# Two buffers for the expert layer's normed rows, and a quarter of the expert rows added by VectorE

## The edit

`hc` gets two buffers, taken in turn by batch, and `c_norm` waits for the dot products of the batch before the last. Half-groups 3, 7, 11 and 15 are no longer added by TensorE: VectorE adds their four rows one after the other straight into `xall`, and no diagonals are made for them. The counts of `rows_used` become one semaphore for each slot of the ring. All five order lists are new. `zeros` is taken from unused rows of `g_raw`, and `d_pT` shares its memory with `e_pT`.

```diff
+    BY_DVE = (3, 7, 11, 15)
+    BY_PE = tuple(j for j in range(HALVES) if j not in BY_DVE)
...
     ORDER["vector"] = [
...
-        ("c_dot13", -3), ("b_add", -2), ("c_dot14", -3), ("c_coef13", -3), ("e_probs", -4), ("c_stats", -2), ("c_coef14", -3), ("c_dot15", -3),
-        ("c_norm", -2), ("c_coef15", -3), ("b_norm", -1), ("a_k", 0), ("c_s0", -2), ("c_s1", -2), ("c_s2", -2), ("c_s3", -2),
+        ("c_dot11", -5), ("a_k", -2), ("c_coef10", -5), ("c_coef11", -5), ("b_norm", -3), ("add11", -5), ("c_s0", -4), ("c_s1", -4), ("c_s2", -4),
+        ("c_s3", -4), ("c_dot12", -5), ("a_z", -2), ("c_pair", -4), ("c_coef12", -5), ("c_dot13", -5), ("c_pick0", -4), ("b_g", -3), ("c_pick1", -4),
+        ("c_coef13", -5), ("c_dot14", -5), ("b_scan", -3), ("c_coef14", -5), ("c_weight", -4), ("c_dot15", -5), ("c_m0", -4), ("c_coef15", -5),
...
+        ("b_spread", -3), ("add7", -4), ("c_coef8", -4), ("b_add", -3), ("c_dot9", -4), ("c_stats", -3), ("c_coef9", -4), ("e_u", -5), ("c_norm", -3),
+        ("f_stats", -5), ("c_dot10", -4),
     ]
...
-        h_ad, h_be, hc = sb("h_ad", [P, TILES, D]), sb("h_be", [P, TILES, D]), sb("hc", [P, TILES, D])
-        norm_out = {"a": h_ad, "b": h_be, "c": hc, "d": h_ad, "e": h_be}
+        h_ad, h_be, hc = sb("h_ad", [P, TILES, D]), sb("h_be", [P, TILES, D]), sb("hc", [P, 2, TILES, D])
+
+        def norm_out(s, n):
+            return hc[:, n % 2, :, :] if s == "c" else (h_ad if s in "ad" else h_be)[:, :, :]
...
+        def used(n, j):
+
+            return rows_used[j % RH], HALVES // RH * n + j // RH + 1
...
-                    wait(pool, rows_used, HALVES * n + j - RH + 1)
+                    wait(pool, rows_used[j % RH], used(n, j)[1] - 1)
...
+            def c_up(j):
+                x_of = j // (HALVES // TILES)
+
+                def add_rows(n):
+                    x = xall[:, n, x_of, :]
+                    for k in range(HALF):
+                        last = V.scalar_tensor_tensor(x, rows[:, j % RH, k, D:2 * D], coef[:, j % 2, k:k + 1], x, ALU.mult, ALU.add)
+                        if k < HALF - 1:
+                            chain.link(last)
+                    last.then_inc(rows_used[j % RH], 1)
+                    dve.wait_ge(*used(n, j))
+                return add_rows
...
             def c_norm(n):
-                wait(dve, dotted, HALVES * n)
+                wait(dve, dotted, HALVES * (n - 1))
                 apply_c(n)
...
+            do.update({f"add{j}": c_up(j) for j in BY_DVE})
```

More of the change, by code:

```diff
@@ L59, in first_layers @@
     ORDER["tensor"] = [
[7 rows of a table removed]
-        ("d_hT", -4), ("e_u", -5), ("c_m7", -3),
[4 rows of a table added]
+        ("d_s", -5), ("a_o", -2), ("d_v", -5), ("c_up2", -4), ("d_pT", -5), ("b_m1", -3), ("d_o", -5), ("a_y", -2), ("b_qk0", -3), ("b_m2", -3),
+        ("b_qk1", -3), ("b_m3", -3), ("b_qk2", -3), ("e_hT", -5), ("c_up4", -4), ("e_q", -5), ("b_qk3", -3), ("e_s1", -5), ("e_s0", -5), ("a_hT", -1),
+        ("b_h0", -3), ("c_up5", -4), ("b_h1", -3), ("c_up6", -4), ("e_pT", -5), ("e_o", -5), ("e_y", -5), ("a_k", -1), ("e_u", -5),
@@ L68, in first_layers @@
     ]
     ORDER["scalar"] = [
[5 rows of a table removed]
-        ("e_v", -5), ("e_cT", -4), ("c_diag12", -4), ("e_exp", -5), ("c_tanh13", -4), ("c_diag13", -4), ("c_tanh14", -4), ("e_pT", -5), ("c_hT", -3),
-        ("c_diag14", -4), ("c_tanh15", -4), ("c_q0", -3), ("a_q", -1), ("c_q1", -3), ("c_diag15", -4), ("e_o", -5), ("b_cT", -2), ("b_hT", -2),
-        ("c_mtanh0", -3), ("b_ln", -2), ("a_v", -1), ("e_y", -5),
+        ("c_tanh9", -5), ("c_diag9", -5), ("c_hT", -4), ("a_q", -2), ("c_tanh10", -5), ("e_cT", -5), ("c_tanh11", -5), ("c_q1", -4), ("c_q0", -4),
@@ new lines, in first_layers @@
+        ("c_diag10", -5), ("c_tanh12", -5), ("b_hT", -3), ("b_cT", -3), ("c_tanh13", -5), ("e_v", -5), ("e_k", -5), ("a_exp", -2), ("c_diag12", -5),
+        ("b_ln", -3), ("c_diag13", -5), ("c_tanh14", -5), ("c_exp", -4), ("c_mtanh0", -4), ("c_diag14", -5), ("b_low", -3), ("c_tanh15", -5),
+        ("a_v", -2), ("c_tanh0", -4), ("c_mtanh1", -4), ("c_diag0", -4), ("d_hT", -5), ("c_tanh1", -4), ("b_m0", -3), ("c_diag1", -4),
+        ("c_tanh2", -4), ("d_q", -5), ("c_diag2", -4), ("c_tanh3", -4), ("d_exp", -5), ("d_v", -5), ("a_o", -2), ("d_pT", -5), ("b_m1", -3),
@@ L78, in first_layers @@
+        ("c_tanh4", -4), ("b_m2", -3), ("c_diag4", -4), ("c_tanh5", -4), ("b_m3", -3), ("e_q", -5), ("c_tanh6", -4), ("c_diag5", -4), ("c_diag6", -4),
+        ("c_tanh7", -4), ("e_exp", -5), ("e_pT", -5), ("a_hT", -1), ("c_tanh8", -4), ("e_o", -5), ("c_diag8", -4), ("e_y", -5),
     ]
     ORDER["vector"] = [
-        ("c_pair", -3), ("c_pick0", -3), ("c_pick1", -3), ("a_stats", 0), ("c_m0", -3), ("c_m1", -3), ("b_g", -2), ("c_add", -4), ("c_m2", -3),
-        ("c_m3", -3), ("d_stats", -4), ("c_dot0", -3), ("b_scan", -2), ("d_norm", -4), ("c_weight", -3), ("c_coef0", -3), ("c_dot1", -3), ("a_z", -1),
[8 rows of a table removed]
[6 rows of a table added]
@@ new lines, in first_layers @@
+        ("c_dot4", -4), ("d_o", -5), ("a_stats", 0), ("e_stats", -5), ("a_y", -2), ("c_coef4", -4), ("e_norm", -5), ("b_stats", -2), ("e_hT", -5),
+        ("c_dot5", -4), ("b_qk0", -3), ("b_qk1", -3), ("c_coef5", -4), ("b_qk2", -3), ("c_dot6", -4), ("b_qk3", -3), ("c_dot7", -4), ("e_s", -5),
+        ("c_coef6", -4), ("e_low", -5), ("b_h0", -3), ("b_h1", -3), ("e_probs", -5), ("c_coef7", -4), ("b_centre", -3), ("c_dot8", -4),
+        ("b_spread", -3), ("add7", -4), ("c_coef8", -4), ("b_add", -3), ("c_dot9", -4), ("c_stats", -3), ("c_coef9", -4), ("e_u", -5), ("c_norm", -3),
@@ L90, in first_layers @@
+        ("f_stats", -5), ("c_dot10", -4),
     ]
     ORDER["gpsimd"] = [
[3 rows of a table removed]
-        ("f_rstd", -6),
[3 rows of a table added]
+        ("f_rstd", -5),
     ]
     ORDER["sync"] = [
-        ("e_mask", -5), ("e_ctx", -5), ("b_ctx", -3),
+        ("b_ctx", -4), ("e_mask", -5), ("e_ctx", -4),
     ]
@@ L109, in first_layers @@
     BANKS = 7
-    TO_ACC = [f"c_up{i}" for i in range(HALVES)] + ["c_y0", "c_y1"]
+    TO_ACC = [f"c_up{i}" for i in BY_PE] + ["c_y0", "c_y1"]
     PS_EVENTS = [event for event in pieces("tensor") if event[0] not in TO_ACC]
@@ L144, in first_layers @@
         minus_half = sb("minus_half", [P, 8])
-        zeros = sb("zeros", [H4, SEQ])
-        h_ad, h_be, hc = sb("h_ad", [P, TILES, D]), sb("h_be", [P, TILES, D]), sb("hc", [P, TILES, D])
-        norm_out = {"a": h_ad, "b": h_be, "c": hc, "d": h_ad, "e": h_be}
+        h_ad, h_be, hc = sb("h_ad", [P, TILES, D]), sb("h_be", [P, TILES, D]), sb("hc", [P, 2, TILES, D])
+        def norm_out(s, n):
+            return hc[:, n % 2, :, :] if s == "c" else (h_ad if s in "ad" else h_be)[:, :, :]
         norm_bufs = {s: (sb("bn_" + s, [P, TILES, 6]), sb("mv_" + s, [P, TILES, 2]), sb("var_eps_" + s, [P, TILES]), sb("rstd_" + s, [P, TILES])) for s in "abcde"}
@@ L163, in first_layers @@
         g_raw = sb("g_raw", [36, SEQ])
+        zeros = g_raw[0:H4, :]
         gT = sb("gT", [P, 2, TILES, H4])
@@ L191, in first_layers @@
         mT = sb("mT", [P, MC, SEQ])
-        d_p, d_pT = sb("d_p", [P, 3 * P]), sb("d_pT", [P, 3 * P])
+        d_p = sb("d_p", [P, 3 * P])
         d_top, d_neg, d_sum, d_inv = (sb(x, [P, TILES]) for x in ("d_top", "d_neg", "d_sum", "d_inv"))
@@ L205, in first_layers @@
         e_pT = sb("e_pT", [P, TILES, H4, 4 * NB])
+        d_pT = e_pT[:, :, :, :].rearrange("p t g n -> p (t g n)")[:, 0:3 * P]
         e_o = sb("e_o", [P, 2 * 4 * NB])
@@ L225, in first_layers @@
         gathered = [sem(f"gathered{i}") for i in range(RH)]
-        rows_used = sem("rows_used")
+        rows_used = [sem(f"rows_used{i}") for i in range(RH)]
         dotted, tanhed, coef_ready, diag_made = sem("dotted"), sem("tanhed"), sem("coef_ready"), sem("diag_made")
@@ L242, in __init__, with diags @@
                 self.full = c + 1
+        def used(n, j):
+            return rows_used[j % RH], HALVES // RH * n + j // RH + 1
+        def diags(n, j):
+            return len(BY_PE) * n + sum(i <= j for i in BY_PE)
         def last_before(name, n, readers):
@@ L429, in normed_turn @@
             def normed_turn(s):
-                src = norm_out[s]
                 def hT(n):
                     pe.wait_ge(normed[s], n + 1)
-                    turn(s + "_hT", n, lambda t, k: src[:, t, k * P:(k + 1) * P])
+                    turn(s + "_hT", n, lambda t, k: norm_out(s, n)[:, t, k * P:(k + 1) * P])
                 return hT
@@ L593, in add_rows @@
                     wait(pe, c_added, n)
-                    pe.wait_ge(diag_made, HALVES * n + j + 1)
+                    pe.wait_ge(diag_made, diags(n, j))
                     for k in range(HALF):
-                        last = pe.matmul(acc[:, j // (HALVES // TILES), :], diag[:, j % 2, k, :], rows[:, j % RH, k, D:2 * D],
+                        last = pe.matmul(acc[:, j // (HALVES // TILES), :], diag[:, BY_PE.index(j) % 2, k, :], rows[:, j % RH, k, D:2 * D],
```

(27 more changed lines are left out.)

## The program it belongs to

```python
def _L0_ffn_ref(hidden_states, Wq, keys, down_embed, up_embed, Wg, Wu, Wd):   # c
    q = hidden_states @ Wq.T                    # 4 heads, two halves
    sim = jnp.einsum('pbthn,hkpn->pbthk', q, keys)
    ...                                         # top 8 of each half, top 8 of the 64 sums
    indices = jnp.take_along_axis(all_indices, pk, axis=-1)
    down = down_embed[indices]
    up = up_embed[indices]
    w = jnp.einsum('btd,bthkd->bthk', hidden_states, down)
    w = jax.nn.silu(w) * jax.nn.softmax(scores, axis=-1)
    experts_states = jnp.einsum('bthk,bthkd->btd', w, up)
    mlp = jax.nn.silu(hidden_states @ Wg.T) * (hidden_states @ Wu.T) @ Wd.T
    return mlp + experts_states

x = x + attention(layernorm(x))                 # a
x = x + mlstm(layernorm(x), ctx)                # b
x = x + _L0_ffn_ref(layernorm(x), ...)          # c
x = x + causal_attention(layernorm(x))          # d
x = x + cross_attention(layernorm(x), ctx)      # e
for i in range(6):
    x = attn_layer(shift_tokens(x), ...) + x
    x = ffn_layer(shift_tokens(x), ...) + x
```

## The kernel as it stood

| | before |
|---|---|
| time, median of 3 runs (us) | 4209.42 (4205.61 to 4210.65) |
| profiled execution, its own time (us) | 4205.65 |
| its span (us) | 4203.9 |
| mean granted TensorE clock | 0.953 |
| PE / DVE / ACT / POOL busy (us) | 3888.4 / 2822.6 / 2268.7 / 2247.5 |
| gathers of expert rows, moved by the software queue (MB) | 134.25 |

### One profiled run, no edit

One profiled execution on the slowest core, in us unless ns is written; L12 is line 12 of the kernel. 1 busy time (PEld: TensorE's weight loads), 2 busy tenths in 40 slices (PEclk: granted clock), 3 DMA queues, 4 the chain that ended last, 5 costly groups with the idle time before them and its releaser, 6 DMA issues. The chain is left out here.

```text
span 4203.9 us, 76621 instructions
## 1 busy us (share of the span) xinstructions
PE 3888.4 (92%) x25848; PEld 2830.6 (67%) x25848; DVE 2822.6 (67%) x9145; ACT 2268.7 (54%) x6540; POOL 2247.5 (53%) x2090
## 2 busy tenths in 40 slices
PE   7788888888757999999999999999999999999996
PEld 5576666666534676777777777777777777777775
DVE  4566666565436777777777777777777777777763
ACT  2333333322215676667666766676666666666662
POOL 1655456444526655655565556555655555555530
PEclk8899889888879999999999999999999999999998
DMA  3865546453800001010010101010010100010000
GB/s 116 165 138 123 117 129 165 112 122 109 197 31 6 11 11 43 18 30 12 11 41 18 33 12 34 24 33 11 10 38 21 32 11 20 29 33 21 7 6 26
DMA packets 137361, 223.54 MB, mean 53 GB/s; under 512 B 24657, under 2 KB 98321, under 8 KB 135441
## 3 DMA queue, kind: packets, MB, share of 16 engines
q0 software_dynamic: 40960, 134.25, 13.8%
q1 hardware_dynamic: 96016, 84.41, 6.4%
HBM read 191.39 MB, written 2.10 MB: 46 GB/s over the span
## 5 line engine op out<-in xcount | busy, mean ns | idle before, releaser
L1553 PE MATMUL pj<-w_qkv,l_xT 128*128 128x512 f32 x2304 | 1061.3, 597 | 6.1 <-ACT l_qk_sq L1700 3.2
L1498 POOL TENSOR_TENSOR l_qk_rot<-l_qk_cos,l_qk_sin 128x512 f32<-128x512 f32 x384 | 561.2, 1462 | 850.7 <-DVE l_qk_sin L1808 566.5
L377 POOL DMA_INDIRECT f_rows<-in_emb,f_expert x512 | 516.5, 1009 | 492.1 <-DVE f_expert L1028 237.3
L1553 PEld LDWEIGHTS pj<-w_qkv,l_xT 128*128 128x128 f32 x2304 | 412.9, 191 | 384.6 <-issue 370.6
L1713 ACT ACTIVATE l_probs<-l_probs,l_low 128x128 f32<-128x128 f32 x1536 | 593.9, 391 | 1.8
L1633 PE MATMUL pj<-l_xnT,l_w 128*128 128x256 f32 x2112 | 511.0, 387 | 9.2 <-PEq L1655 8.0
L1800 DVE TENSOR_REDUCE l_ss<-l_qk_sq 128x8 f32<-128x512 f32 x384 | 261.6, 681 | 331.0 <-ACT l_qk_sq L1700 177.0
L1826 DVE CUSTOM_DVE_ANT_0 l_probs<-sc,l_shut,l_r_q 128x128 f32<-128x128 f32 x1536 | 440.2, 344 | 55.6 <-PE tp L1592 45.7
L1679 ACT ACTIVATE l_qk_raw<-pj 128x512 f32<-128x512 f32 x384 | 227.0, 591 | 430.1 <-PE pj L1553 417.9
L1633 PEld LDWEIGHTS pj<-l_xnT,l_w 128*128 128x128 f32 x2112 | 383.5, 190 | 72.7 <-issue 22.8
L596 PE MATMUL facc<-f_rows,f_diag 128*128 128x256 f32 x1024 | 298.8, 441 | 59.3 <-ACT f_diag L789 39.0
(11 more groups left out here) (309 smaller groups left out, 7305.2 us busy)
## 6 DMA issues: line engine op xcount, KB each, us to landing
w_qkv<-in_L_ffn_Wqkv SPq DMA_DIRECT2D x12, 1024.0 KB
l_w<-in_ff_w SPq DMA_DIRECT2D x6, 1408.0 KB, 6.1
f_rows<-in_emb,f_expert POOLq DMA_INDIRECT x512
w_o<-in_L_ffn_Wo SPq DMA_DIRECT2D x6, 1024.0 KB
w_qkv<-in_L_ffn_Wqkv SPq DMA_DIRECT2D x12, 512.0 KB
l_xs<-l_stream SPq DMA_DIRECT2D x48, 128.0 KB
l_xf<-l_stream SPq DMA_DIRECT2D x48, 128.0 KB
l_xs<-l_stream SPq DMA_DIRECT2D x48, 127.0 KB
```

Source lines behind the costliest of these rows:

```text
L377: pool.indirect_dma_start(rows[:, j % RH, k, :], None, dram["emb"], bass.IndirectOffsetOnAxis(ap=expert[:, n % 2, at:at + 1], axis=0)).the ...
L1498: pool.tensor_tensor(qk_rot[:, i % ROTS, :], qk_cos[:, b, :], qk_sin[:, b, :], ALU.add).then_inc(rotated if s == 0 else pool_front, 1)
L1553: last = pe.matmul(pj[b][:, :], xT[:, k, t * P:(t + 1) * P], w_qkv[:, k, s * INNER + c * 512:s * INNER + (c + 1) * 512], start=(k == 0), s ...
```

## Forecast, written ahead of the run

TensorE was to bound the first layers once the loop opened: period 134.6 to 121 us (111 work, about 10 idle). Seven periods of 13.7 us saved give 96 us, all else unchanged: 4115 us, range 4060 to 4185.

## Timing with the edit

The kernel now needs 1.7% less time.

The changed kernel took 4134.15 us (median of 8 runs, 4127.67 to 4154.32), the kernel before 4211.18 us (4203.66 to 4219.25): a ratio of 0.9827, 95% interval 0.9807 to 0.9847. That is 77 us less; 4115 us was forecast, with a range of 4060 to 4185. A ratio from the second round needs care: the layers behind the first ones, whose code nobody changed, took 2994 to 3000 us in every profile of every round (from the last statistics of the first layers to the end of the span), and the kernel before was not profiled in the second, so where its 24 to 27 us more were spent is not shown; a ratio from that round may be up to 0.6% too low.

The account below looks back on a forecast made before the run.

Parts of the forecast that it names:

- The loop is opened: Expert layer, first layers: a second normed-row buffer and new order take GpSimd's 29.7 us wait per batch off the loop.
- What is left is TensorE, and taking 9.3 us of additions from it sets the new period: First layers: TensorE's work falls from 120 to about 111 us per batch; with about 10 idle, the period is 121 us.
- VectorE's additions cost about 8 us a batch and stay off the path: Sixteen added operations per batch raise VectorE from 89 to 97 us, still below TensorE.
- Filling and draining stay as they are: First layers: time before the first expert norm (75.6 us) and after the last (1018.0 us) was taken as unchanged.

Follow-up runs that it names:

- the second round: One of three timing rounds: kernel before 4234.81 us there; also TensorE adding all (4150.62), additions alone moved (4209.65), nobody adding the moved half-groups (4147.03).

## Review

### Why the prediction was right, and where its reason was not

The main cause of the gain is the opened loop of the expert layer, by the second buffer and the order together. With one buffer, the norm of a batch had to wait for all dot products of the batch before, and the routing came only then: GpSimd stood 30.4 us of each 134.6 us period before its gathers, waiting for the expert numbers. With two buffers and the new order this wait is gone, and the period is 121.9 us. The relief of TensorE, the other half of the change, is not what did it. With TensorE adding all rows as before, buffer and order alone took 4150.6 us. By the ratio to the kernel before that is the whole gain (0.9807, 0.9780 to 0.9834, against 0.9827 and 0.9844 for two timings of the full change); by the times themselves, against 4211 and 4208 us before and 4134 and 4140 us with the full change, it is three quarters of it or more. The two readings differ because the kernel before took 4235 us in the round of that run. With the old order and one buffer, the relief alone left the period at 135.6 us (4209.7 us, a ratio of 0.9942).

Buffer and order were not taken apart. Without the second buffer the new order, which puts the next norm ahead of the last dot products, cannot run. The second buffer with the old order could run and was not tried; in that order the norm stands behind the last dot product in VectorE's own list, so the buffer alone could hardly move it.

- **The loop is opened: right.** It was the first step of the prediction and it named the wait, 29.7 us a batch.
- **What is left is TensorE, and taking 9.3 us of additions from it sets the new period: wrong.** This is the step that failed. The sum was 111 us of work and 10 of idle, 121 us; measured were 107.4 and 14.6. The two misses nearly cancel, so that the period came out at 121.9 is luck. With TensorE adding everything the period was 123.3 us, and the time at most 16 us longer, where 8.7 us a batch would be 70 us. In that comparison TensorE did not even get the relief: it was busy 107.4 us a period with a quarter of the additions gone, and 110.7 us with all of them, 3.3 us less, where a quarter of the sums is 278.3 / 4 / 8 = 8.7 us. The other 5.4 us, a difference of these numbers, did not come off: TensorE ran at a granted clock of 0.86 to 0.87 in four of five periods, against 0.90 to 0.92, and an expert addition took 437 ns instead of 421.
- **VectorE's additions cost about 8 us a batch and stay off the path: right.** One takes 486 ns (422 were taken from the dot product), 62.2 / 8 = 7.8 us a batch. With these additions left out and done by nobody the kernel took 4147.0 us, a ratio of 0.9797 (0.9770 to 0.9824), the same as with TensorE doing them, and the period was 124.1 us and not the 114 that 8 us less on the path would give.
- **What the prediction had no term for: the gathers.** They hold the new period. With half of them left out it fell from 121.9 to 106.1 us and the time by 138 us, with the lists of TensorE and VectorE unchanged: TensorE's idle time fell by 9.3 us a period (14.6 to 5.3), and its work took 6.6 us less (107.4 to 100.8) at a higher clock. GpSimd was busy only 69 us of 122. How the gathers do it is open. In the changed kernel GpSimd waits 32.4 us a period (9.5 before) for a slot of the ring, the four places that hold the gathered rows of a half-group each, and a ring that is filled too late was the explanation that this run was made to try. But with half of the gathers GpSimd's wait grew to 50 us a period, and in five periods of the changed kernel VectorE never stood for gathered rows (32.5 us in five periods before), so a late slot is not seen to delay anyone. Leaving out gathers also halved their traffic and GpSimd's time for them (0.96 us and a pause of 0.30 for each, 64 a batch), and it removed most of the idle time of TensorE and ScalarE that ends on nothing the profile shows: 26.1 to 6.4 us and 111 to 5.6 us, in 610 and 510 us. No run changes one of these alone; a ring of more slots was not tried.
- **Filling and draining stay as they are: wrong by 16 us (15 in the second profile).** The first norm of the expert layer started at 89.0 us (85.3 in a second profile) where it was 75.6, and from the last norm to the last statistics of the first layers it took 191.5 us (942.6 to 1134.1) where it was 188.8 (1018.0 to 1206.8). The sum closes: 7 x (134.6 - 121.9) = 89, less 13.4, less 2.7, is 72.8 us; the first matmul of the local layers came 72.5 us sooner, at 1157.05 instead of 1229.58 us. In the filling VectorE stood 10.22 us for the load of a later batch's x with an addition of batch 0 behind it. Moving that piece brought the addition forward by 8 us and the first norm not clearly, so most of the 13.4 us stays unexplained. These 16 us, and seven periods that gave 89 us where 96 were put in (134.6 less 121 is 13.6 and not 13.7, which is under 1 us of it), are why some 73 us came between the two profiles (77 between the medians) instead of 96.

The Trainium skill, in "Perfetto Trace Analysis", section "Identifying the Most-Contended Engine", says to optimize first the engine with the highest occupancy, with TensorE judged by its share of peak FLOPs or its weight loads and not by its matmuls. By busy time that is VectorE in the changed kernel, at 93.4 of 122 us, before the weight loads at 84.5; here the measurements differ from the rule: taking 8 us a batch off VectorE gave nothing that could be measured, and halving the gathers of GpSimd, the engine at 68.8, gave 138 us. The Trainium skill, in "Perfetto Trace Analysis", section "Optimization Strategy", says that the same gap repeating on the engine that should be saturated can mean that there are too few buffers. The 32.4 us that GpSimd waits for a slot in each period are a repeating gap, but on an engine that is not the fullest, and no run here shows that more slots would help.

### What to carry to other kernels

Where several engines run fixed lists in a pipeline, look for the wait that closes a loop over all of them, such as the norm that waited here for the last dot products, and open it with buffer and order together. Do not take the length of a wait for its price: 30 us opened here gave 13, and with half of the gathers GpSimd's wait for a slot grew by 18 us a period while the period fell by 16. Ask whether anyone waits for the engine that waits, and find the price by a run that makes one link lighter. Work taken from an engine that is nearly full can be worth little until a run shows that its load, and not its order or its partners, sets the period.

### What was not expected of the hardware

TensorE's granted clock fell when work was taken from it and something else held the period. With a quarter of the expert sums taken away it was 0.86 to 0.87 in four of five periods, with all of them 0.90 to 0.92: the mean time of one of these matmuls was 437 ns with 768 of them and 421 ns with 1024. With the old order and one buffer the same move took the clock from 0.85 to 0.91 down to 0.83 to 0.88, and the mean from 441 to 483 ns. With half of the gathers left out, so that TensorE stood idle less, it was 0.90 to 0.97 and 408 ns. Two sets of eight of these matmuls in TensorE's timeline of the changed kernel (start, us, what):

```profile
633.46 3.75 PE L607 MATMUL facc<-f_rows,f_diag 128*128 128x256 f32 x8 [1.53 <-ACT f_diag L804]
640.88 1.89 PE L607 MATMUL facc<-f_rows,f_diag 128*128 128x256 f32 x8
```

The first set ran at half clock (1.2 GHz; granted 0.52 from 633 to 638 us), after a stretch from 626 to 633 us in which TensorE was busy only 2.1 of 7 us, the last 1.5 us of it a wait for these diagonals; the second ran at full clock (2.4 GHz). With the additions gone TensorE was idle 14.6 us a period instead of 12.5 (123.2 less 110.7), and in the comparison with all of them left on TensorE 5.4 of the 8.7 us did not come off its busy time.
